# Differential attention: split queries and keys stacked without clearing, the rows of ones by a transfer

### Which function is being tuned?

```python
def _L1_attn_ref(x, Wq, bq, Wk, bk, Wv, bv, Wp, bp, lambda_q1, ...):   # NUM_HEADS = 16, hd = 8
    q = (x @ Wq.T + bq).reshape(Bb, Nn, H, hd).transpose(0, 2, 1, 3)   # k, v alike
    q1, q2 = (q[:, :H2], q[:, H2:])
    ...
    a1 = jax.nn.softmax(jnp.einsum('bhnd,bhmd->bhnm', q1, k1) * scale, axis=-1)
    x1 = jnp.einsum('bhnm,bhmd->bhnd', a1, v1).transpose(0, 2, 1, 3).reshape(Bb, Nn, C // 2)
    a2 = jax.nn.softmax(jnp.einsum('bhnd,bhmd->bhnm', q2, k2) * scale, axis=-1)
    ...
```

### Which lines change?

The two stacks are no longer cleared, and GpSimd doesn't set ones in them. The matmuls of the first pass run over the 48 rows that the transfers fill, those of the second over 51: the rows of the maxima move from partition 64 to 48, next to the others. GpSimd sets a small tile of ones early, and SyncE copies it into the three rows of `k_st`, 32 times along each, with one transfer after the same wait for `ln_centred`. The first matmul of the second pass waits for it. Counts of the semaphore `cleared` drop by three everywhere.

```diff
-        MAX_ROW = 64
+        MAX_ROW = 6 * HD
...
+        ones_bf = sb("ones_bf", [3, BANK], BF16)
+
         def pool_clear(pool):
+            pool.memset(ones_bf[:, :], 1.0).then_inc(sem("ones_set"), 1)
             for n in range(2):
                 pool.memset(l_probs[n][:, :], 0.0).then_inc(sem("cleared"), 1)
 
         def pool_clear_stacks(pool):
             pool.wait_ge(*prepared("x1_ready"))
             pool.memset(v9, 1.0).then_inc(sem("cleared"), 1)
-            pool.wait_ge(sem("ln_centred"), 6)
-            pool.memset(q_st, 0.0).then_inc(sem("cleared"), 1)
-            pool.memset(k_st, 0.0).then_inc(sem("cleared"), 1)
-            pool.wait_ge(sem("cleared"), 5)
-            pool.memset(k_st[MAX_ROW:MAX_ROW + 32], 1.0).then_inc(sem("cleared"), 1)
...
-        def stacked(st, h, first, count):
-            return st[:, h * TOK + first:h * TOK + first + count]
+        def stacked(st, h, first, count, rows=MAX_ROW):
+
+            return st[0:rows, h * TOK + first:h * TOK + first + count]
...
+                if u == 0:
+                    pe.wait_ge(sem("ones_stacked"), 16)
...
-                        last = mm(bank[:, kt * S:(kt + 1) * S], stacked(k_st, h, b * S + kt * P, P),
-                                  stacked(q_st, h, b * S, S), start=True, stop=True)
+                        last = mm(bank[:, kt * S:(kt + 1) * S], stacked(k_st, h, b * S + kt * P, P, MAX_ROW + 3),
+                                  stacked(q_st, h, b * S, S, MAX_ROW + 3), start=True, stop=True)
...
         def sync_stack(sp):
 
+            sp.wait_ge(sem("ln_centred"), 6)
+            sp.wait_ge(sem("ones_set"), 1)
+            sp.dma_start(k_st[MAX_ROW:MAX_ROW + 3].rearrange("p (r c) -> p r c", c=BANK),
+                         rep(ones_bf[:, :].unsqueeze(1), [3, H * TOK // BANK, BANK])).then_inc(sem("ones_stacked"), 16)
...
-                if half == 0:
-                    sp.wait_ge(sem("cleared"), 6)
...
-            dve.wait_ge(sem("cleared"), 6)
+            dve.wait_ge(sem("cleared"), 3)
...
-            pe.wait_ge(sem("cleared"), 15)
+            pe.wait_ge(sem("cleared"), 12)
```

More of the change, by code:

```diff
@@ L1602, in act_local @@
                     if j == 1:
-                        act.wait_ge(sem("cleared"), 15)
+                        act.wait_ge(sem("cleared"), 12)
                     for x in range(2):
```

### What did one profiled run look like?

The page is one execution under the profiler, slowest core; times in us unless marked ns, Lnnn a source line. Parts: engine busy times, 40 slices in busy tenths (PEclk is TensorE's granted clock), DMA queues, the critical chain, the costliest instruction groups (busy, mean ns, idle before and its releaser), DMA issues.

```text
span 701.3 us, 7547 instructions
## 1 busy us (share of the span) xinstructions
PE 490.7 (70%) x2801; PEld 284.5 (41%) x2802; DVE 411.3 (59%) x640; ACT 279.1 (40%) x611; POOL 197.3 (28%) x96
## 2 busy tenths in 40 slices
PE   4984875871037225699402789989996899899967
PEld 4572322320013113355201754358852343488522
DVE  4327993436976327942599956656642566556423
ACT  0313993424020400178211017537725176387341
POOL 4520600009930000000297405414410064143200
PEclk9995999896568757799955799999998999999989
DMA  8007000000000575000000000000000000000000
GB/s 347 32 2 273 26 1 0 0 1 0 0 0 0 102 112 56 6 7 1 1 0 0 1 0 1 1 1 1 3 0 0 1 0 1 0 2 1 1 0 30
DMA packets 9338, 17.75 MB, mean 25 GB/s; under 512 B 2790, under 2 KB 7718, under 8 KB 8918
## 3 DMA queue, kind: packets, MB, share of 16 engines
q1 hardware_dynamic: 9302, 17.28, 9.4%
HBM read 14.92 MB, written 2.36 MB: 25 GB/s over the span
## 4 chain that ended last, share of the span: by engine, by line
PE 50%; DVE 25%; ACT 13%; DMA 6%; issue 4%; SPq 1%; POOL 0%; DVEq 0%; ACTq 0%
PE ps L1508 6%; ACT arena L372 5%; PE ps L1574 4%; PE ps L1538 3%; PE ps L1453 3%; PE ps L1462 3%; DMA qk_scratch<-arena 3%; PE ps L1522 3%; DVE sm L1204 3%; DMA arena<-qk_scratch 2%; DVE arena L1320 2%; PE ps L1444 2%; PE ps L651 2%; PE ps L1481 2%; PE ps L1558 2%
## 5 line engine op out<-in xcount | busy, mean ns | idle before, releaser
L1661 POOL TENSOR_TENSOR arena<-arena 128x1024 f32<-128x1024 f32 x16 | 37.7, 2359 | 88.0 <-DVE arena L1700 88.0
L1508 PE MATMUL ps<-arena 128*128 128x128 f32 (+1 forms) x256 | 53.5, 328 | 5.2 <-DVE arena L1712 3.9
L1099 ACT ACTIVATE arena<-ps 128x1024 f32<-128x1024 f32 x32 | 31.0, 1021 | 65.0 <-PE ps L1013 64.9
L1307 POOL TENSOR_TENSOR arena<-arena 128x1024 f32<-128x1024 f32 x5 | 15.1, 3031 | 147.4 <-ACT arena L1281 146.9
L1270 PE MATMUL ps<-pack_sb,arena 128*128 128x128 f32 x160 | 23.7, 321 | 40.3 <-DVE arena L1320 30.9
L1204 DVE TENSOR_REDUCE sm<-ps 128x8 f32<-128x2048 f32 (+1 forms) x19 | 35.8, 1945 | 24.8 <-PE ps L1053 24.8
L1053 PE MATMUL ps<-arena 128*128 128x256 bf16 x128 | 24.2, 354 | 37.3 <-DMA arena<-qk_scratch 28.8
L1732 DVE TENSOR_REDUCE sm<-ps 128x4 f32<-128x512 f32 (+1 forms) x32 | 26.4, 825 | 37.9 <-PE ps L1510 36.1
L1508 PEld LDWEIGHTS ps<-arena 128*128 128x128 f32 x256 | 38.5, 190 | 15.4 <-DVE arena L1712 6.1
L372 ACT ACTIVATE arena<-ps,sm 128x256 f32<-128x256 f32 x112 | 41.0, 919 | 9.4 <-PE ps L305 9.4
L1270 PEld LDWEIGHTS ps<-pack_sb,arena 128*128 128x128 f32 x160 | 23.1, 235 | 40.9 <-DVE arena L1320 31.2
(11 more groups left out here) (325 smaller groups left out, 1170.4 us busy)
## 6 DMA issues: line engine op xcount, KB each, us to landing
pack_sb<-pack SPq DMA_DIRECT2D x2, 2118.5 KB, 10.4
pack_sb<-pack SPq DMA_DIRECT2D x1, 1876.0 KB, 10.8
qk_scratch<-arena SPq DMA_DIRECT2D x4, 384.0 KB, 8.0
arena<-qk_scratch SPq DMA_DIRECT2D x4, 384.0 KB
arena<-qk_scratch SPq DMA_DIRECT2D x4, 256.0 KB
pack_sb<-pack SPq DMA_DIRECT2D x1, 1001.5 KB, 6.7
arena<-pack SPq DMA_DIRECT2D x1, 979.0 KB, 4.8
pack_sb<-pack SPq DMA_DIRECT2D x1, 836.5 KB, 12.1
```

The source lines that it names most:

```text
L1099: act.activation(probs[u % 4], banks(2 * (u % 2)), ACT.Exp, scale=HD ** -0.5).then_inc(sem("probs_ready"), 1)
L1508: mm(ps[:, o:o + n], q_l[h][:, tile[t]], k_l[h // 2][:, k0:k0 + n], start=True, stop=False, skip_group_check=True)
L1661: pool.tensor_tensor(k_l[j % 4], k_l[j % 4], l_rot[j % 2], ALU.add).then_inc(sem("l_roped"), 1)
```

### How fast was the old version?

| what | value |
|---|---|
| device time | 702.4 us, median of 3 (698.09 to 703.28) |
| span of the profiled execution | 701.3 us |
| busy: PE, DVE, ACT, POOL | 490.7, 411.3, 279.1, 197.3 us |
| chain that ended last | PE 50%, DVE 25%, ACT 13%, DMA 6%, issue 4% |
| mean granted TensorE clock, 165 to 198 us | 0.50 |
| mean granted TensorE clock, 198 to 228 us | 0.76 |

### What happened to the run time?

Run time went down by 3.5%.

The changed kernel takes 676.4 us (median of 4, from 675.9 to 685.0) against 701.8 us before (median of 4, from 698.1 to 703.3), a ratio of 0.965 with a 95% interval of 0.958 to 0.972. The span of the profiled execution goes from 701.3 to 674.6 us.

A forecast was written before the change was run, and what follows sets the result against it. The prediction took VectorE, slowed by GpSimd's memsets while TensorE waits for the quantized input, as the bound. From 701.8 us, about 30 us for three tensor-scalars and 1 us for the clock came off: 671 us, range 664 to 678 us.

The forecast's parts named there:

- everything behind c_lo moves forward as a block: Work after the quantized input: driven by data, it would all start earlier together, by the about 30 us saved.
- The transfer that now sets the rows of ones: Ones copied into the stack on an idle queue at 158 us, far ahead of the scores: claimed off the path.
- The step that failed: Matmuls of the scores: the same 256 columns over 48 or 51 rows instead of 128, expected to take the same time each.
- The 1 us put on an earlier recovery of the clock: Stretch at granted clock 0.50 behind the quantization: TensorE idles less, so the clock may recover sooner, an estimated 1 us saved.
- the main term: Three VectorE tensor-scalars held up by GpSimd memsets: 32.1 us become 2.2 us or less, about 30 us saved.

### Why was the prediction nearly right, and where one step failed?

The main cause of the gain is that GpSimd's three long memsets held up VectorE on the path, and are gone. The prediction said this from the trace: three tensor-scalar instructions of VectorE, each ending within 0.6 us of the end of a memset, at 7.72, 10.19 and 14.20 us. Put at no more than 0.75 us each, that made about 30 us. After the change they took 0.81, 0.23 and 0.69 us, and the chain of waits from the norm's last subtraction of the mean (L511) to `c_lo`, the second bf16 half of the FFN's input, fell from 44.8 to 14.6 us, by 30.2 us. The chain after the change:

```profile
157.29 0.70 DVE arena L511
...
164.62 0.82 DVE arena L721
...
170.60 1.24 DVE c_lo L837
...
248.01 1.90 PE ps L1054 x8
```

The memsets were never what the stacks waited for: they ended 32 us before the first transfer of the stacking. With the memsets put back alone, everything else as changed, the three durations returned to 7.72, 10.19 and 14.20 us and the kernel took 709.2 us (one run). With the same memsets in 16 pieces each, the longest of the three was 1.40 us and the kernel took 688.8 us (one run). So such a tensor-scalar waits for the memset instruction that is running, not until all the bytes are written.

The Trainium skill's "SBUF — State Buffer", in the section "Who interferes with whom", says that GpSimd and VectorE's two-port modes, which tensor-scalar operations can enter and reductions can't, take a shared pair of ports for a whole instruction, and the other blocks meanwhile. The trace agrees: under one memset the tensor-scalar over four elements a partition took 10.19 us and the reduction over 1,024 elements 1.22 us.

That everything behind c_lo moves forward as a block was right as far as the scores. From the end of `c_lo` to the first matmul of scores over the second half of the tokens, 76.1 us passed before and 76.2 us after. The transfer that now sets the rows of ones cost nothing to be seen: it was issued at 158.0 us, 44 us ahead of the next one on its queue.

The step that failed is that the matmuls of the scores over 48 or 51 rows would take the same time as over 128, a term put at nothing. At the same clock they do: the first 16 took 3.57 us in both kernels, at a granted clock of 0.50. What was left out is the clock. The mean of a matmul went from 354 to 414 ns in the first pass and from 280 to 298 ns in the second, because the granted clock was 0.50, 1.2 GHz, for the whole 46 us from the first of them on, where before it was 0.74 and 0.73. From the first matmul of the second half to the last exponential 60.4 us passed instead of 55.8, a loss of 4.6 us. What lowers the clock there is the number of rows: with the matmuls over all 128 again, the other rows zeroed by a transfer and no memset, the clock was 0.74 and 0.66 and that stretch took 56.5 us. The three kernels that use 48 rows (the changed one, that with the memsets put back, that with the memsets in pieces) all show 0.50 in both halves. By which mechanism fewer rows keep the clock low stays open. They didn't keep it low everywhere: in the rest of the second pass, where matmuls over 51 rows alternate with others over 128, it was 1.00.

The 1 us put on an earlier recovery of the clock behind the quantization didn't come. The seven matmuls at the head of the FFN that lie on the chain took 3.21 us before and after.

The terms of the span add up: 30.2 us from the three instructions, less 4.6 us in the scores, less 0.4 us by which the stretch began later, and 1.5 us by which the token stage and the local layers were shorter, give 26.7 us, the difference of the spans (701.3 to 674.6). The 1.5 us lie where nothing was changed, and the time of that part varies by more than this: taken from the last exponential to the end, the five kernels (before, after and three variants of the changed one) took 366.2 to 370.2 us, and the changed one has the shortest. Without the 4.6 us the sum would come to about 672 us, next to the 671 us that were forecast, but no run measured that: the kernel with all 128 rows took 675.0 us, as it was 4.0 us longer behind the last exponential. So the loss in the scores is shown for that stretch and not for the whole time. That 676.4 us lies inside the range of 664 to 678 us is due to the size of the main term; the clock of the scores was not in the sum.

### What carries over to other kernels?

A memset on an idle engine isn't free because nobody waits for its result: look in the timeline for instructions of another engine that end where it ends and are many times longer than their like elsewhere. Clear on GpSimd in short pieces, or not at all, while VectorE has tensor-scalar work on the path: here the same memsets whole, in 16 pieces each and left out went with 709.2, 688.8 and 676.4 us. And where matmuls are narrowed to fewer rows, read the granted clock of that stretch before and after: the columns and the instructions can be the same and TensorE still stay at half speed, as it did here for 46 us. Compare such a stretch by itself, as a gain of some us in it can be lost in the spread of what follows (4.0 us here).

### What was not expected of the hardware?

A tensor-scalar over four elements a partition took 10.19 us under a memset, and 0.23 us without it, while one over a single element a partition, 0.2 us earlier under the same memset, took 0.15 us. A memset of 32 partitions took as long as one of 128 (14.18 and 14.30 us for 16,384 bf16 elements each), so by these two rows clearing fewer partitions would not have shortened the wait. In the first pass of scores matmuls over 48 rows had a granted clock of 0.50 throughout, where the same matmuls over 128 rows, of which the same 48 carry data, had 0.74 over the first half of the tokens and 0.66 to 0.73 over the second.
